# Third expert product from rounded hi and lo parts in a two-layer attention and expert kernel

## The edit

w3 is split into a part rounded to float32r (ScalarE) and the rest (VectorE), and so are the activations behind the second relu, which ScalarE computes twice: once rounded, once in float32. TensorE does three float32r products (hi by hi, lo by hi, hi by lo) for each float32 product of the third layer. VectorE's loop is now by steps: split w3 of s, split the activations of s-1, weigh s-2. The first two products stay as they are.

```diff
@@ -1384,6 +1384,11 @@
         acts = sb("acts", [P, 3, 2, KD * GT])
         xg = sb("xg", [P, XR, Q, D])
 
+
+        w3_hi, w3_lo = sb("w3_hi", [P, 2, KD * D], F32R), sb("w3_lo", [P, 2, KD * D], F32R)
+        h2_hi, h2_lo = sb("h2_hi", [P, 2, KD * GT], F32R), sb("h2_lo", [P, 2, KD * GT], F32R)
+        w3_hi_done, w3_lo_done, h2_hi_done, h2_lo_done = (sem(nm) for nm in ("w3_hi", "w3_lo", "h2_hi", "h2_lo"))
+
         def act_in(n, e):
 
             return acts[:, n, e % 2, :]
@@ -1488,15 +1493,17 @@
                 mm.then_inc(h_done[n], 1)
 
             def last_layer(e):
-                pe.wait_ge(relu_done[1], e + 1)
+                pe.wait_ge(w3_lo_done, e + 1)
+                pe.wait_ge(h2_lo_done, e + 1)
                 reach(pe, y_ready, e - 1)
                 if e == 0:
                     pe.wait_ge(choice_made, 4)
                 for q in range(Q):
                     for kd in range(KD):
                         cols = slice(kd * GT + q * P, kd * GT + q * P + P)
-                        mm = pe.matmul(y_bank[e % 2][:, bass.ts(q, D)], act_in(2, e)[:, cols], weights(e, 2, kd, 0, D),
-                                       start=(kd == 0), stop=(kd == KD - 1))
+                        for n, (ht, wt) in enumerate(((h2_hi, w3_hi), (h2_lo, w3_hi), (h2_hi, w3_lo))):
+                            mm = pe.matmul(y_bank[e % 2][:, bass.ts(q, D)], ht[:, e % 2, cols], wt[:, e % 2, bass.ts(kd, D)],
+                                           start=(kd == 0 and n == 0), stop=(kd == KD - 1 and n == 2))
                 mm.then_inc(y_done, 1)
 
             pe.wait_ge(const_in, 48)
@@ -1538,7 +1545,14 @@
             def relu(e, n):
                 act.wait_ge(h_done[n], e + 1)
                 reach(act, y_done if n else h_done[1], e - 1)
+                if n:
+                    act.activation(h2_hi[:, e % 2, :], h_bank[n][e % 2][:], ACT.Relu, bias=bias[:, n, e:e + 1]).then_inc(h2_hi_done, 1)
                 act.activation(act_in(n + 1, e), h_bank[n][e % 2][:], ACT.Relu, bias=bias[:, n, e:e + 1]).then_inc(relu_done[n], 1)
+
+            def round_w3(e):
+                act.wait_ge(w_in[e % R], 48 * (e // R + 1))
+                reach(act, y_done, e - 1)
+                act.activation(w3_hi[:, e % 2, :], w[:, e % R, 2 * KD * D:WC], ACT.Copy).then_inc(w3_hi_done, 1)
 
             for i in range(B * NT):
                 b, t = divmod(i, NT)
@@ -1568,6 +1582,7 @@
                     input_copy(s + 1)
                 if s < E1:
                     relu(s, 0)
+                    round_w3(s)
                 if s >= 1:
                     relu(s - 1, 1)
 
@@ -1579,6 +1594,17 @@
                 count[0] += 1
                 ins.then_inc(step, 1)
                 dve.wait_ge(step, count[0])
+
+            def split_w3(e):
+                dve.wait_ge(w3_hi_done, e + 1)
+                reach(dve, y_done, e - 1)
+                dve.tensor_tensor(w3_lo[:, e % 2, :], w[:, e % R, 2 * KD * D:WC], w3_hi[:, e % 2, :].bitcast(F32),
+                                  ALU.subtract).then_inc(w3_lo_done, 1)
+
+            def split_h2(e):
+                dve.wait_ge(relu_done[1], e + 1)
+                dve.tensor_tensor(h2_lo[:, e % 2, :], act_in(2, e), h2_hi[:, e % 2, :].bitcast(F32),
+                                  ALU.subtract).then_inc(h2_lo_done, 1)
 
             def weigh(e):
                 dve.wait_ge(y_done, e + 1)
@@ -1653,8 +1679,13 @@
                 dve.tensor_tensor(gatew[at, :, :], of_half(e_val[at, 0, :]), of_half(rz[at, :]),
                                   ALU.mult).then_inc(choice_made, 1)
             dve.wait_ge(choice_made, 4)
-            for e in range(E1):
-                weigh(e)
+            for s in range(E1 + 2):
+                if s < E1:
+                    split_w3(s)
+                if 1 <= s <= E1:
+                    split_h2(s - 1)
+                if s >= 2:
+                    weigh(s - 2)
 
         @block.gpsimd
         def _(pool):
```

## The computation

```python
def _L1_ffn_ref(x, Wg, bg, w1, b1, w2, b2, w3, b3):
    K = 64
    B, S, D = x.shape
    ...
    vals, idx = jax.lax.top_k(pv, K)
    tok = x[bidx, idx]
    h = jax.nn.relu(jnp.einsum('bekd,edo->beko', tok, w1) + b1b)
    h = jax.nn.relu(jnp.einsum('bekd,edo->beko', h, w2) + b2b)
    h = jnp.einsum('bekd,edo->beko', h, w3) + b3b
    out = h * vals[..., None]
    outputs = jnp.zeros((B, S, O), x.dtype).at[bidx, idx].add(out)
```

## The kernel as it stood

| what | value |
|---|---|
| median of three runs | 1090.88 us (1089.73 to 1091.44) |
| time of the profiled execution | 1091.79 us |
| its span in the profile | 1090.0 us |
| TensorE busy, whole span | 990.8 us (91%) |
| TensorE's granted clock, 980 to 1070 us | 1.00 of full speed |
| 945 to 1090 us: TensorE idle before turns (L1470), ended by the gather's DMA | 14.0 us |
| 945 to 1090 us: VectorE idle before weighing (L1588), ended by TensorE's third product | 90.1 us |

### Its profile

How to read it: one execution, slowest core, us unless ns; L and a number is a source line. 1 busy time by engine, 2 the same in 40 slices (tenths; PEclk the granted TensorE clock), 3 DMA queues, 4 the chain that set the end, 5 groups by cost and what they waited for, 6 DMA issues and landing times. The chain is left out here.

```text
span 1090.0 us, 19106 instructions
## 1 busy us (share of the span) xinstructions
PE 990.8 (91%) x7000; PEld 882.3 (81%) x7000; DVE 695.3 (64%) x1529; ACT 485.8 (45%) x1048; POOL 518.1 (48%) x568
## 2 busy tenths in 40 slices
PE   8799999479999999999999799999999997639983
PEld 5699999268899999999998599999999997328773
DVE  3688888585667676666844677877877875541111
ACT  4666665144334243343422555655656653413320
POOL 0477888753010010002000276776776776545775
PEclk9999999679999999999999899999999999859997
DMA  9000000130220201202100000000000000936883
GB/s 304 1 1 2 2 2 1 56 101 1 79 78 1 78 37 41 77 0 78 56 24 1 9 2 1 2 2 2 1 2 2 1 2 1 360 116 147 223 192 44
DMA packets 49123, 57.88 MB, mean 53 GB/s; under 512 B 5000, under 2 KB 45328, under 8 KB 49040
## 3 DMA queue, kind: packets, MB, share of 16 engines
q1 hardware_dynamic: 42896, 48.38, 13.5%
q0 software_dynamic: 6144, 8.39, 4.3%
HBM read 44.18 MB, written 12.58 MB: 52 GB/s over the span
## 5 line engine op out<-in xcount | busy, mean ns | idle before, releaser
L1064 ACT ACTIVATE f0.hid<-banks,f0.b 128x512 f32<-128x512 f32 x128 | 88.4, 690 | 230.0 <-PE banks L941 227.9
L958 PE MATMUL banks<-f0.w_hi,f0.h_hi 128*128 128x256 f32 x512 | 146.1, 285 | 0.0
L958 PE MATMUL banks<-f0.w_hi,f0.h_lo 128*128 128x256 f32 x512 | 142.7, 279 | 0.0
L958 PE MATMUL banks<-f0.w_lo,f0.h_hi 128*128 128x256 f32 x512 | 142.5, 278 | 0.0
L92 POOL TENSOR_TENSOR wait_carry<-one 128x1 f32<-128x1 f32 x35 | 7.8, 223 | 272.4 <-DVE f0.xn L1130 148.3
L700 POOL TENSOR_TENSOR a1.pT_lo<-a1.pT,a1.pT_hi 128x640 fp32r<-128x640 f32 x64 | 100.5, 1571 | 72.1 <-ACT a1.pT L522 72.1
L1149 DVE CAST f0.h_hi<-f0.hid 128x512 fp32r<-128x512 f32 x128 | 56.0, 437 | 122.9 <-ACT f0.hid L1064 122.6
L941 PE MATMUL banks<-f0.xT_hi,f0.w_hi 128*128 128x512 f32 x256 | 101.4, 396 | 8.6 <-DVE f0.w_lo L1143 8.6
L941 PE MATMUL banks<-f0.xT_hi,f0.w_lo 128*128 128x512 f32 x256 | 101.9, 398 | 0.0
L941 PE MATMUL banks<-f0.xT_lo,f0.w_hi 128*128 128x512 f32 x256 | 101.5, 396 | 0.0
L958 PEld LDWEIGHTS banks<-f0.w_hi,f0.h_hi 128*128 128x128 f32 x512 | 96.6, 189 | 5.3 <-issue 1.1
(11 more groups left out here) (240 smaller groups left out, 2852.5 us busy)
## 6 DMA issues: line engine op xcount, KB each, us to landing
stage<-f_w SPq DMA_DIRECT2D x16, 1024.0 KB, 6.3
f1.w<-f_w SPq DMA_DIRECT2D x48, 256.0 KB, 4.1
x_res<-x_in SPq DMA_DIRECT2D x4, 1024.0 KB, 12.3
xn_rows<-f1.xn SPq DMA_DIRECT2D x4, 1024.0 KB, 8.9
out<-x_res SPq DMA_DIRECT2D x4, 1024.0 KB, 10.3
stage<-a_wqT SPq DMA_DIRECT2D x1, 1024.0 KB, 5.7
stage<-a_wo SPq DMA_DIRECT2D x1, 1024.0 KB, 7.8
a0.w_next<-a_wk SPq DMA_DIRECT2D x1, 768.0 KB, 6.5
```

Of the source, the lines that this page charges most:

```text
L958: mm = pe.matmul(y_of(i, t), ht[:, i % RING, bass.ts(t, P)], w2_of(wt, j, f), start=(f == 0 and n == 0 and t % 2 == 0), stop=(f == FT - 1 ...
L1064: act.activation(hid[:, i % 2, :], h_bank[i % 2][:], ACT.Gelu, bias=b1[:, j, f:f + 1]).then_inc(gelu_done, 1)
```

## Expected

The prediction took GpSimd's queue of gathers and scatter-adds to bound the middle of the expert stage, and landings its end. From 1090.88 us, 2 x 2.7 - 1.2 = +4.2 us gave 1095.0 us, range 1091.8 to 1098.5.

## Measured

The edit hardly moved the run time (+0.50%).

The changed kernel takes 1098.77 us (median of seven runs, 1094.59 to 1101.09) against 1092.02 us of the kernel before on the same chips (seven runs, 1089.73 to 1095.81). The ratio is 1.0050, with a 95% interval of 1.0033 to 1.0066: about 5.5 us slower; the two medians alone lie 6.75 us apart, and the text goes by the ratio. 1.0050 times the 1090.88 us from which the prediction started is 1096.3 us, against the 1095.0 us (1091.8 to 1098.5) predicted.

The account below looks back on a forecast made before the run.

Parts of the forecast that it names:

- The weighing comes 2.7 us later: VectorE, expert stage: rounding about 0.6 us, two relus at 0.69, a subtraction at 0.69, semaphores 0.1 precede weighing s-2.
- TensorE's saving becomes waiting: Expert stage: TensorE waits for gathered rows (14.0 us in all), so 0.4 us saved an expert becomes more waiting.
- three products on the chain: Third products of the first expert, the one freeing the last weight buffer, and the third last: together -1.2 us.
- The delay counts twice: Late weighing counts at the first scatter and at expert 13, behind which only landing-paced scatters follow: 2 x 2.7 us.
- two savings of 0.4: Shorter third products counted on the chain besides the first expert's: the one freeing the last weight buffer, and the third last.
- GpSimd's queue keeps its pace of 6.42 us an expert: Middle of expert stage: the same scatter of neighbouring experts starts 6.42 us apart, waiting only for its own queue.
- The first product ends 0.4 us earlier: First expert's third product, on the chain: twelve matmuls take 1.35 us instead of 1.74, saving 0.4 us.
- the sum of +4.2 us: Whole kernel: weighing delay counted twice, less the savings on the chain, 2 x 2.7 - 1.2 = +4.2 us.

## Review

### Why the prediction was right, and where its terms were off

Predicted were 1095.0 us (1091.8 to 1098.5) from 1090.88 us; the measured ratio puts the changed kernel at 1096.3 us. It became about 5.5 us slower (ratio 1.0050, 1.0033 to 1.0066) mainly because VectorE weighs an expert's result later. In the changed program order the weighing stands behind two subtractions. The second of them needs relus that ScalarE runs only after it has rounded w3 into a buffer that the third product of the same step still reads. The weighing so starts 2.5 us behind its product instead of 0.1, and the first scatter 4.34 us behind it instead of 1.93. With the weighing put ahead of the subtractions, and all the new work kept, the kernel took 1092.39 us, a ratio of 1.0007 (0.9992 to 1.0021): that order accounts for about 4.7 of the 5.5 us.

- *The weighing comes 2.7 us later* (a rounding, two relus, a subtraction and 0.1 us for semaphores that stood on no row). Right in cause, a little large: 2.4 us. The instructions overlap: each starts 0.53 to 0.72 us behind the one before it, less than the lengths that were added up. Giving the parts of w3 a third buffer cut the delay to 0.5 us and the ratio to 1.0028 (1.0008 to 1.0047), the way that its chain of causes asks, though that interval is too wide to say that the loss fell as much as the delay.
- *TensorE's saving becomes waiting, but for three products on the chain, 1.2 us.* Right that it becomes waiting; whether three products count, 1.2 us, is less than the runs can tell. The product fell from 1.74 to 1.45 us, 0.3 instead of 0.4. With the float32 product put back and everything else kept, the kernel took 1097.84 us, ratio 1.0053 (1.0033 to 1.0072), the same as the changed one within the intervals, while TensorE's idle time before the turns was 16.8 us instead of 20.6 (before the change 14.0). Sixteen savings on the time would have made 16 x 0.29 = 4.6 us.
- *The delay counts twice, alike, at the first scatter and at expert 13.* This step was mis-sized. With experts 0 to 7 weighed ahead and the tail left late the ratio is 1.0009 (0.9996 to 1.0021), so nearly the whole loss hangs on the first half; with only experts 8 to 15 ahead it is 1.0032 (1.0019 to 1.0046). In the changed kernel's trace the stretch from the last gather to the last scatter grew by 1.0 us, from 27.3 to 28.3, where 2.7 less two savings of 0.4, so 1.9 us, had been forecast. Weighing 13 was late by 2.5 us there too, but 1.9 us of that were made up ahead of it: product 13 ended 10.4 us behind the last turn instead of 11.5, and the last turn started 2.8 us behind the last gather instead of 3.7. Both are readings of one trace each.
- *GpSimd's queue keeps its pace of 6.42 us an expert.* A change of this pace was put at nothing without a reason, and the trace shows one: the first scatters of experts 0 to 9 are 6.73 us apart in the mean, before 6.50, which is 2.1 us over nine steps. In that stretch five scatters took 1.66 to 2.07 us instead of 1.58, each started under a running subtraction; they make 1.6 us together. With the weighing ahead and the subtractions cut to 64 of 512 columns no scatter was longer than 1.64 us, but the time was not measurably shorter (ratio 0.9997, 0.9984 to 1.0010, against 1.0007 with whole ones), so how much of the 2.1 us is theirs stays open.
- *The first product ends 0.4 us earlier* (one of the three savings). It did not in the traces: 42.5 us behind the first instruction of the choice, before 42.4. TensorE's granted clock rose from half (1.2 GHz) to full (2.4 GHz) later: it was 0.50 until 980.0 us and 0.69 in the half microsecond behind that, 33.9 us behind that first instruction; before it was 0.71 from 978.0 to 978.5 us, 33.2 us behind it. As an estimate from these means, 0.65 us more at half clock cost about 0.3 us, as much as the shorter product saved.

By stretches of the traces the forecast was +2.3 us up to the first scatter (2.7 less 0.4), nothing up to the last gather and +1.9 us behind it; they show +2.5, +2.1 and +1.0. That the sum of +4.2 us came near the measured 5.5 is thus in part luck: the excess at the tail (0.9 us) stood against a pace that was left at nothing (2.1 us). The direction was not luck. It rested on the step that the runs bear out most clearly: the order of VectorE's program in front of a queue that has next to no gaps.

### What to carry to other kernels

When a change puts new work on an engine that is mostly idle (VectorE was busy 13.9 of the 90 us from 980 to 1070 us before), read its program order: work that is ready late holds up everything behind it, however low the busy share, and what is held up counts where it feeds a queue that has no gaps. Put the instruction that releases the bottleneck ahead of the one that prepares a later step; here that move took the loss to where it could no longer be told from none (ratio 1.0007, 0.9992 to 1.0021), and a third buffer took away a part of it (1.0028, 1.0008 to 1.0047). A saving on an engine that waits for that queue bought little but more waiting.

### What the runs showed of the hardware

A scatter or gather that GpSimd issues while VectorE runs a subtraction of two SBUF tiles takes longer, by nearly what is left of the subtraction: with 0.45, 0.55 and 0.61 us left, the scatters of the changed kernel took 0.30, 0.43 and 0.49 us more than 1.58. In the kernel with the float32 product put back, a gather that started with 0.61 us left, at 1047.71 us, took 1.50 us instead of 1.02. A subtraction that begins inside a scatter does not lengthen it, and itself takes its usual 0.69 us (the one at 1028.80 us in the scatter from 1028.58, which took 1.58). Weighing, which reads PSUM, had no such effect: before, the scatter at 1056.34 us began under a weighing that ran from 1056.19 to 1057.18, and took its 1.58 us. The Trainium skill, page "SBUF — State Buffer", section "Who interferes with whom", says that a VectorE instruction with two SBUF inputs contends with a GpSimd instruction that reads SBUF, and that the order in which they were issued decides which of the two is blocked. The traces agree for a scatter behind a subtraction, but not for a subtraction begun inside a scatter, which took its usual 0.69 us. The same section infers that such a subtraction leaves the making of DMA descriptors alone; the 2.07 us scatter shows that these indirect DMAs are held up all the same, and no run here tells which part of their work it is.

TensorE's clock rose at different points of the same work. Busy time and granted clock by stretch (us, PE, PEld, DVE, ACT, POOL, then the clock), first the changed kernel, in whose expert loop TensorE made its first turn at 971.92 us and worked without a gap from 974.45 us on:

```profile
976.00:980.00 4.00, 4.00 (x12) 3.23 (x12) 0.00 (x0) 1.18 (x3) 3.09 (x4) 0.50 0.38 112
980.00:984.00 4.00, 4.00 (x21) 3.51 (x20) 1.45 (x2) 2.29 (x5) 1.94 (x3) 0.96 0.37 107
```

and the kernel with the weighing ahead, whose choice began 0.3 us later:

```profile
976.00:980.00 4.00, 4.00 (x19) 3.41 (x18) 0.27 (x1) 1.97 (x4) 3.09 (x4) 0.82 0.38 106
```

The second kernel's first product ended 1.6 us sooner (40.9 us behind the choice's first instruction against 42.5), though nothing up to there differs between them. A single pair of traces is therefore no measure of a term below 2 us at the start of this loop; the repeated runs are.

The mean granted clock of a run goes with its time as well: of the 27 runs of the kernel before on one chip the fastest (1089.62 us) had 0.962 and the slowest (1096.04 us) 0.955. It does not explain the loss. Of the runs on that chip with a mean clock of 0.955 or 0.956, five with the late weighing (the float32 product put back) took 1098.0 us in the mean, four with the weighing ahead 1093.9 us, and eight of the kernel before 1094.2 us.
